# Causal attention: one mask product for each PSUM bank, with identity and mask in the 32-bit kind of the scores

### What is the reference?

```python
scores = jnp.einsum('bhqd,bhkd->bhqk', Q, K) / jnp.sqrt(jnp.float32(D_HEAD))
causal = jnp.tril(jnp.ones((n_ctx, n_ctx), dtype=bool))
scores = jnp.where(causal, scores, jnp.float32(-jnp.inf))
A = jax.nn.softmax(scores, axis=-1)
AV = jnp.einsum('bhqk,bhkd->bhqd', A, V)
```

### What was edited?

The mask and an identity are made in 32-bit floats and copied by GpSimd into tiles of the kind F32R, which the scores have; before, both were bf16. A bank's mask is then laid by one product after the scores of all its heads: the mask is broadcast over the heads, and the output is the diagonal blocks of all heads in the bank. Only the first head's first product has the start flag. The second attention has no mask and keeps its instructions.

```diff
-def make_constants(nc, x_dram, x_sb, x_loaded, ident, ident_bf, mask_q):
+def make_constants(nc, x_dram, x_sb, x_loaded, ident, ident_bf, ident_r, mask_q):
...
+        mask = s.sbuf("mask", [P, P])
...
-            for t in (ident, ident_bf, mask_q):
+            for t in (ident, ident_bf, mask):
                 pool.memset(t[:, :], 0.0).then_inc(filled, 1)
...
-            pool.affine_select(out=mask_q[:, :], in_=mask_q[:, :], compare_op=ALU.is_ge, fill=NEG, base=0,
+            pool.affine_select(out=mask[:, :], in_=mask[:, :], compare_op=ALU.is_ge, fill=NEG, base=0,
                                pattern=[[-1, P]], channel_multiplier=1).then_inc(shaped, 1)
             pool.wait_ge(shaped, 3)
+            pool.tensor_copy(ident_r[:, :], ident[:, :]).then_inc(rounded, 1)
+            pool.tensor_copy(mask_q[:, :], mask[:, :]).then_inc(rounded, 1)
+            pool.wait_ge(rounded, 2)
...
-                    for a_h, h in enumerate(groups[step][n]):
+                    hs = groups[step][n]
+                    for a_h, h in enumerate(hs):
                         out = ps_1[:, bank, a_h * width(i):(a_h + 1) * width(i)]
                         for a in range(len(parts)):
                             rows_a = NEG_ROW if a == last_part else P
                             ins = pe.matmul(out, qs[a][z][0:rows_a, h, i * P:(i + 1) * P],
                                             ks[a][z][0:rows_a, h, 0:width(i)],
-                                            start=a == 0, stop=a == last_part and not causal)
-                        if causal:
-                            ins = pe.matmul(out[:, i * P:(i + 1) * P], ident_bf[:, :], mask_q[:, :],
-                                            start=False, stop=True)
+                                            start=a == 0 and (a_h == 0 or not causal),
+                                            stop=a == last_part and not causal)
+                    if causal:
+
+                        diagonals = ps_1[:, bank, 0:len(hs) * width(i)].rearrange("p (h w) -> p h w", h=len(hs))
+                        ins = pe.matmul(diagonals[:, :, i * P:(i + 1) * P], ident_r[:, :],
+                                        mask_q[:, :].unsqueeze(1).to_broadcast([P, len(hs), P]),
+                                        start=False, stop=True)
                     ins.then_inc(s1_done, 1)
...
-        mask_q = s.sbuf("mask_q", [P, P], BF16)
+        ident_r = s.sbuf("ident_r", [P, P], F32R)
+        mask_q = s.sbuf("mask_q", [P, P], F32R)
```

More of the change, by code:

```diff
@@ L52, in load_x @@
     sp.dma_start(x_sb[:, c * CT:(c + 1) * CT, :], x_dram[c].rearrange("(i p) d -> p i d", p=P)).then_inc(x_loaded[c], 16)
-def make_constants(nc, x_dram, x_sb, x_loaded, ident, ident_bf, mask_q):
+def make_constants(nc, x_dram, x_sb, x_loaded, ident, ident_bf, ident_r, mask_q):
     with ExitStack() as ctx:
         s = Scope(nc, ctx, "const")
-        filled, shaped = s.sem("filled"), s.sem("shaped")
+        filled, shaped, rounded = s.sem("filled"), s.sem("shaped"), s.sem("rounded")
+        mask = s.sbuf("mask", [P, P])
         block = ctx.enter_context(nc.Block())
@@ L544, in exists, with attention @@
         return 0 <= self.n < UNITS
-def attention(nc, tag, x_sb, ident, ident_bf, mask_q, stacks, pitch, causal, scale, normed,
+def attention(nc, tag, x_sb, ident, ident_r, mask_q, stacks, pitch, causal, scale, normed,
               codes=None, decoder=None, n_decoded=0):
@@ L2073, in program @@
         x_loaded = [s.sem(f"x_loaded{c}") for c in range(NCH)]
-        make_constants(nc, a["L0_attn_X"], x_sb, x_loaded, ident, ident_bf, mask_q)
+        make_constants(nc, a["L0_attn_X"], x_sb, x_loaded, ident, ident_bf, ident_r, mask_q)
         w0, w1 = ({n: a[f"L{layer}_attn_{n}"] for n in ("Wq", "bq", "Wk", "bk", "Wv", "bv", "Wo", "bo")}
@@ L2091, in program @@
                             a["L0_attn_X"], x_loaded)
-                attention(nc, "att0", x_sb, ident, ident_bf, mask_q, stacks, 32, True, (D // 16) ** -0.5,
+                attention(nc, "att0", x_sb, ident, ident_r, mask_q, stacks, 32, True, (D // 16) ** -0.5,
                           lambda b: None if b else xn, codes, decoder, BESIDE_ATTENTION)
@@ L2101, in program @@
             project_qkv(nc, "qkv1", x_sb, ident, w1, None, q_dram, k_dram, v1, 4, 66, stacks)
-            attention(nc, "att1", x_sb, ident, ident_bf, mask_q, stacks, 66, False, SCALE_1,
+            attention(nc, "att1", x_sb, ident, ident_r, mask_q, stacks, 66, False, SCALE_1,
                       lambda b: rows[:, b * CT:(b + 1) * CT, 0:D])
```

### Where does the old version spend its time?

One profiled execution on the slowest core, in us unless ns is written; L12 is line 12 of the kernel. 1 busy time (PEld: TensorE's weight loads), 2 busy tenths in 40 slices (PEclk: granted clock), 3 DMA queues, 4 the chain that ended last, 5 costly groups with the idle time before them and its releaser, 6 DMA issues. The chain is left out here.

```text
span 1401.0 us, 21357 instructions
## 1 busy us (share of the span) xinstructions
PE 1256.7 (90%) x6241; PEld 881.2 (63%) x6241; DVE 765.6 (55%) x2026; ACT 451.1 (32%) x889; POOL 493.8 (35%) x594
## 2 busy tenths in 40 slices
PE   5879998988899999969799979669999999999975
PEld 3555555656688888856455546447777777777743
DVE  6668877833534343356445535835555555555556
ACT  1215544545533333223234422712222222222210
POOL 7003332324200000020300000957777777777720
PEclk9969999999999999989899989879999999999988
DMA  7798665501000000016643202076677666643257
GB/s 273 224 209 130 98 94 77 85 10 43 18 1 0 1 0 1 1 38 240 194 120 100 73 1 90 19 221 216 200 211 215 202 191 205 211 130 84 49 157 263
DMA packets 107295, 164.51 MB, mean 117 GB/s; under 512 B 24295, under 2 KB 56923, under 8 KB 107200
## 3 DMA queue, kind: packets, MB, share of 16 engines
q1 hardware_dynamic: 89824, 122.49, 33.2%
q0 software_dynamic: 15264, 38.69, 9.6%
q10 hardware_dynamic: 2112, 2.10, 0.4%
HBM read 122.43 MB, written 48.69 MB: 122 GB/s over the span
## 5 line engine op out<-in xcount | busy, mean ns | idle before, releaser
L1788 PE MATMUL experts_ps_gu<-experts_wgu,experts_xt 128*128 x636 | 226.0, 478 | 2.2 <-ACT experts_xt L1834 2.2
L921 DVE TENSOR_REDUCE att_mx<-att_ps 128x1 f32<-128x512 f32 (+3 forms) x240 | 151.8, 652 | 89.1 <-PE att_ps L721 53.3
L721 PE MATMUL att_ps<-stacks_ks,stacks_qs 96*128 96x512 f32 (+4 forms) x384 | 156.7, 476 | 29.7 <-PEq L165 16.2
L1917 POOL DMA_INDIRECT y_parts<-experts_y,moe_target x159 | 163.1, 1026 | 56.7 <-issue 37.5
L1911 POOL DMA_INDIRECT experts_x<-x_rows,moe_source x159 | 155.1, 976 | 58.3 <-issue 47.4
L1834 ACT ACTIVATE experts_xt<-experts_ps_x 128x256 f32<-128x256 f32 x159 | 60.9, 383 | 332.4 <-PE experts_ps_x L1777 326.5
L857 ACT ACTIVATE att_pt<-att_ps 128x1024 f32<-128x1024 f32 (+3 forms) x160 | 121.7, 764 | 133.8 <-PE att_ps L743 133.3
L1808 PE MATMUL experts_ps_y<-experts_wd,experts_ht 96*128 x636 | 163.7, 379 | 0.9 <-DVE experts_ht L1865 0.9
L1788 PEld LDWEIGHTS experts_ps_gu<-experts_wgu,experts_xt 128*128 128x128 f32 x636 | 108.2, 190 | 68.4 <-issue 34.9
L1865 DVE COPY experts_ht<-experts_ps_h 96x256 f32<-96x256 f32 x159 | 66.9, 421 | 119.4 <-PE experts_ps_h L1798 119.2
L721 PEld LDWEIGHTS att_ps<-stacks_ks,stacks_qs 96*128 96x128 f32 (+1 forms) x384 | 80.1, 213 | 81.8 <-issue 43.3
(11 more groups left out here) (224 smaller groups left out, 2225.3 us busy)
## 6 DMA issues: line engine op xcount, KB each, us to landing
experts_wgu<-L_ffn_w_gate_up SPq DMA_DIRECT2D x64, 352.0 KB, 3.4
stacks_qs<-q_parts SPq DMA_DIRECT2D x112, 128.0 KB, 3.2
stacks_ks<-k_parts SPq DMA_DIRECT2D x112, 128.0 KB, 3.4
experts_wd<-L_ffn_w_down SPq DMA_DIRECT2D x64, 192.0 KB, 4.0
combine_got<-y_parts SPq DMA_DIRECT2D x24, 512.0 KB, 8.8
v<-stacks_values SPq DMA_DIRECT2D x4, 1024.0 KB, 6.6
stacks_vs<-v SPq DMA_DIRECT2D x16, 256.0 KB, 6.0
dense_words<-codes SPq DMA_DIRECT2D x3, 1024.0 KB, 10.7
```

The source lines that it names most:

```text
L721: ins = pe.matmul(out, qs[a][z][0:rows_a, h, i * P:(i + 1) * P], ks[a][z][0:rows_a, h, 0:width(i)], start=a == 0, stop=a == last_part and ...
L921: dve.tensor_reduce(mx[:, hs[0]:hs[-1] + 1, i], ps_1[:, (u.n * ng + g) % 2, 0:len(hs) * width(i)] .rearrange("p (h w) -> p h w", h=len(hs) ...
L1788: ins = pe.matmul(ps_gu[:, u.bank, 0:2 * FE], xt[:, u.bank, k, :], at_place(wgu, u, k), start=k == 0, stop=k == KD - 1)
L1917: pool.indirect_dma_start(out=parts_dram[:, :], out_offset=bass.IndirectOffsetOnAxis(ap=target[:, n:n + 1], axis=0), in_=y[n % L][:, :], i ...
```

### How long did it take before?

| | |
|---|---|
| median of 3 runs | 1406.06 us (1402.33 to 1406.96) |
| profiled execution, first to last instruction | 1401.0 us |
| TensorE busy, whole span | 1256.7 us (90%) |
| first attention, 75 to 290 us: TensorE busy | 200.63 of 215 us, 1319 products |
| the same: VectorE, ScalarE, GpSimd busy | 166.46, 101.36, 64.35 us |
| the same: mean granted TensorE clock | 0.91 of full speed |

### What did the forecast say?

It took TensorE's instruction order to set the first attention's pace, VectorE's maxima close behind. Bank terms summed to 0 to +0.3 us a unit, 0 to +5 us in 16 units, partly hidden: predicted 1406.5 us, 1400 to 1412.

### What happened to the run time?

Run time stayed within half a per cent, down by 0.34%.

The kernel after takes 1400.2 us (1399.05 to 1400.61 in 6 executions), the kernel before beside it 1406.51 us (1402.33 to 1409.07): a ratio of 0.9966, with an interval of 0.9953 to 0.998 (the quotient of these two medians alone would be 0.9955; the ratios below differ as slightly from those of the medians beside them). It is faster, by about 0.34%. The forecast was no change with a lean to slower; the time lies just inside its range.

What follows compares the result with a forecast made beforehand.

Steps and rivals of the forecast that it cites:

- no change with a lean to slower: Whole kernel: within 0.3% of the time before, chance 0.62; slower by over 0.3%, 0.18; faster by over 0.3%, 0.2.
- The eight banks of one head: First attention, two wide query tiles: each keeps one mask product with a longer load, 0 to 0.3 us more a unit.
- The two banks of two heads: First attention, 256-column tile: two mask products fewer, a gain of perhaps 0.1 us together.
- the narrow tile's sum: First attention, narrow tile: scores 0.52 us plus mask 0.2 to 0.3 us, against 0.67 us: a loss of about 0.1 us.
- The pair that served as the price: Narrow tile: two products of the scores' kind and 128 columns in 0.26 us, so four scores were put at 0.52 us.
- the unit's sum: First attention, all bank terms together: 0 to +0.3 us a unit, 0 to +5 us in 16 units.
- The way to the other side: First attention: without changing kinds and with five products fewer, 0.4 us saved a unit, 1399 us; faster by over 0.3%, chance 0.2.
- The copies at the start: Kernel's start: the two extra copies fall while the first transfer of x is still awaited; no time was added for them.

### Why was the prediction wrong?

**What was right.** The change acts on TensorE's stream in the first attention, and the sizes are tenths of a microsecond a unit. The eight banks of one head were put at 0 to 0.3 us more a unit for their wider mask; the lower end came true, as they take 7.04 us after and 7.07 us before. Their mask's weight load doubled from 100 to 201 ns, but it begins while the score product ahead of it still runs (at 265.59 us, under a score of 0.45 us from 265.54 us): a 512-column score and its mask take 0.35 us after and 0.36 us before. The two banks of two heads, 256 columns each, were to gain perhaps 0.1 us together and gained 0.11 us, though not evenly: one goes from 0.83 to 0.71 us, the other from 0.95 to 0.96 us.

**The main cause of the faster time.** The one product that lays the masks of all heads of a bank takes 0.22 us off each unit at the full clock, 12.58 to 12.37 us. Over 16 units that is an estimated 3.5 us of the measured 5 to 6 us (1400.2 us against 1406.51 us, and 1399.5 us against 1404.58 us in a second comparison). With the merged product left in bf16 a unit still took 12.33 us; with the 32-bit kind alone, and a mask product for each head, it took 12.69 us and the kernel 1.0015 of the time before. So merging is what pays in the attention, and the kind has no part in it. That it makes most of the gain in whole times is worked out from the units, and not shown by a whole time of its own.

**The step that failed: the narrow tile's sum.** In the tile that holds four heads of 128 columns in one bank, the forecast priced the four score products at 0.52 us, from a pair of products of like shape in 0.26 us, added 0.2 to 0.3 us for one 512-column mask, and held the 0.72 to 0.82 us against 0.67 us: a loss of about 0.1 us. Measured, the four scores take 0.39 us (263.07 to 263.46): without masks between them their loads follow one another at about 0.1 us. The pair that served as the price stood right behind a short mask: behind the 512-column mask, where its first weight load runs under the mask's stream, the same pair takes 0.17 us. So the sum also ended too early. Up to the start of that pair the tile takes 0.69 us, hardly more than the 0.67 us before; counted up to the product behind the pair it goes from 0.93 us to 0.86 us, a gain of 0.07 us. With it and the eight banks at nothing, the unit's sum is 0.2 us less and not 0 to 0.3 us more.

**The way to the other side.** The strongest one was said to be a cost of changing kinds at every mask, 0.4 us a unit and 1399 us. That the time came out near it is luck, as this mechanism did not show here: with four masks in the narrow tile the bf16 form was the cheaper one, 0.17 us for a score with its mask against 0.21 us, since a bf16 load and the next score load began within 0.01 us of each other.

**The copies at the start.** They were dismissed, as they fall while the first transfer of x is awaited. They do, but they also shift a row of GpSimd memsets by 0.6 us. Before, a VectorE instruction of the first layer norm ended only with such a memset (1.75 us); with the copies alone it took 0.57 us, and TensorE's first product began at 12.94 us in place of 14.09 us. In all five traces with the copies the attention's first scores began at 72.9 to 73.5 us, and in the three without them at 74.3 to 75.3 us. About 1 us of such differences is not the copies': the kernel before and the merged bf16 kernel without copies open alike, and their first scores stand at 75.35 and 74.32 us. What remains in the total is open: with the copies alone the kernel took 0.9993 of the time before (0.9976 to 1.001).

**What the clock took back.** The merged kernels ran at a lower mean clock than the kernel before: 0.943 to 0.946 against 0.947 to 0.948 (the kind alone, unmerged, had 0.946). One place is the tail of the attention, where four products of the output projection took 1.82 to 2.08 us in four of five traces of merged kernels, and 1.13 us in the fifth and in all three others. Estimated from a line through the kernel before's executions in each comparison (0.7 to 1.0 us for 0.001 of clock), at equal clock the merged bf16 kernel without the copies would be 4.8 and 5.0 us faster than before, the copies alone 0.9 us, and both together 7.7 us. So merging is the larger part by this estimate too. That the denser stream is what lowered the clock is not shown.

**What stays open.** The attention's 3.5 us and the opening's 1 to 2 us add up to the measured gain, but the parts do not show cleanly in whole times. The merged bf16 product took 0.9992 and 0.9982 without the copies and 0.9962 with them, at like steady units; the first two intervals hold 1. The granted clock of single executions hides such parts: of 29 executions of the kernel before, the times run from 1400.63 us at a mean granted clock of 0.952 to 1410.93 us at 0.943. Whether the copies earn their part through the opening or by where the later stages meet the clock was not separated.

### What carries over to other kernels?

Price a product by the whole run of products up to the point where the stream is the same again, not by its own slot: a longer stream gives the next weight load room to hide, and short products with loads of their own expose it. One product over several blocks of a bank was worth having here, where it took away such short products. A wider operand kind cost nothing where its load lay under a long stream, and 0.04 us for a score with its mask where it did not. Read a gain of 0.3% from the stage's own steady period at the full clock (it agreed within 0.01 us for one kernel's traces), since whole times of one kernel moved by 0.7% with the granted clock; and look in other stages for what a lower clock takes back.

### What did the runs show of the hardware?

- A VectorE operation on 4 elements in each partition took 1.75 us, 1.63 us and 1.67 us in the three traces where it began just behind the start of a GpSimd memset of 64x2048 elements, and 0.57 us with the copies alone, where such a memset was near its end. In the trace of before and in that of the copies alone it ended 0.02 us after the memset.
- In the first 30 us the granted clock in the profile's windows is 1.00, yet TensorE's projection products of 512 columns began their weight loads 0.85 us apart up to 22.6 us and 0.43 us apart from 23.3 us in the kernel before; in the kernel after the spacing halved at 19.4 us. The spacings differ by two, as its levels of 1.2 and 2.4 GHz do, so the granted clock that a profile gives for an opening is not to be trusted.
- Weight loads of 128 columns took 0.19 us in the 32-bit kind and 0.10 us in bf16. In the kernel with the kind alone, 32-bit loads began 0.11 us apart, so each overlapped the one before it; in the kernel before, a bf16 load and the 32-bit load behind it began within 0.01 us of each other.
